# Second LayerNorm, VectorE's order around QKV, gate-up banks and the sums of the last pair, moved in a fused adaLN block

**Profiler page.** One profiled execution on the slowest core, in us unless ns is written; L12 is line 12 of the kernel. 1 busy time (PEld: TensorE's weight loads), 2 busy tenths in 40 slices (PEclk: granted clock), 3 DMA queues, 4 the chain that ended last, 5 costly groups with the idle time before them and its releaser, 6 DMA issues.

```text
span 2780.3 us, 34141 instructions
## 1 busy us (share of the span) xinstructions
PE 2141.8 (77%) x10104; PEld 1171.7 (42%) x10104; DVE 1546.4 (56%) x3292; ACT 1331.2 (48%) x2335; POOL 1136.4 (41%) x996
## 2 busy tenths in 40 slices
PE   3678776888878888888878888888878888877740
PEld 2123132444444544444454545444544545455530
DVE  5636564646574665647565665646575655453320
ACT  0464554555555555555546555455555555521100
POOL 1010115100524734273515734373516634455847
PEclk7587787999999999999989999999999999989985
DMA  3554415151725445362626344362627244335532
GB/s 110 155 133 145 71 39 131 58 116 46 176 73 129 113 109 151 77 149 73 175 62 146 96 124 137 90 150 71 165 69 161 75 127 121 84 108 160 159 91 57
DMA packets 229405, 311.36 MB, mean 112 GB/s; under 512 B 28384, under 2 KB 205024, under 8 KB 222320
## 3 DMA queue, kind: packets, MB, share of 16 engines
q1 hardware_dynamic: 95856, 137.16, 20.8%
q10 hardware_dynamic: 100096, 96.49, 11.7%
q0 software_dynamic: 33280, 75.53, 11.0%
HBM read 170.08 MB, written 138.48 MB: 111 GB/s over the span
## 4 chain that ended last, share of the span: by engine, by line
PE 51%; DVE 17%; issue 12%; POOL 10%; ACT 6%; DMA 3%; SPq 0%; DVEq 0%; POOLq 0%; ACTq 0%
PE GU L883 16%; PE S L1004 7%; PE S L1028 7%; PE S L1040 6%; PE Y L937 5%; ACT pt L744 3%; DVE pt L1265 3%; DMA gat<-ys,idx 3%; POOL gat L607 3%; DVE mx L1252 2%; PE T L904 1%; POOL on L557 1%; PE S L1088 1%; PE I L920 1%; POOL acc L624 1%
## 5 line engine op out<-in xcount | busy, mean ns | idle before, releaser
L755 ACT ACTIVATE pt<-S 128x512 f32<-128x512 f32 x1024 | 548.0, 603 | 165.6 <-PE S L1028 157.5
L883 PE MATMUL GU<-w_s,hT 128*128 x1536 | 452.2, 446 | 137.7 <-issue 111.0
L1207 DVE SCALAR_TENSOR_TENSOR ff<-ff,GU 128x256 f32<-128x256 f32 x256 | 107.4, 420 | 669.6 <-ACT ff L695 668.3
L744 ACT ACTIVATE pt<-S 128x1024 bf16<-128x1024 f32 x384 | 385.1, 1028 | 96.4 <-PE S L1004 88.5
L883 PEld LDWEIGHTS GU<-w_s,hT 128*128 128x128 f32 x1536 | 321.9, 219 | 244.9 <-issue 198.8
L1004 PE MATMUL S<-ks,qs 96*128 96x512 bf16 x1024 | 342.4, 440 | 96.3 <-ACT pt L744 49.3
L557 POOL TENSOR_TENSOR on<-on,parts 128x512 f32<-128x512 f32 x64 | 73.6, 1162 | 757.1 <-ACT parts L773 757.1
L607 POOL DMA_INDIRECT gat<-ys,idx x256 | 260.1, 1016 | 276.7 <-DMA ys<-yst 181.6
L1028 PE MATMUL S<-qs,ks 98*128 98x512 bf16 x1024 | 331.9, 402 | 43.8 <-ACT pt L755 31.8
L695 ACT ACTIVATE ff<-GU 128x256 f32<-128x256 f32 x256 | 97.9, 383 | 474.6 <-PE GU L883 474.3
L1265 DVE TENSOR_TENSOR pt<-pt 128x2048 bf16<-128x2048 bf16 (+3 forms) x384 | 316.6, 825 | 9.9
(11 more groups left out here) (167 smaller groups left out, 2999.9 us busy)
## 6 DMA issues: line engine op xcount, KB each, us to landing
ys<-yst ACTq DMA_DIRECT2D x192, 256.0 KB, 2.5
hin<-hs ACTq DMA_DIRECT2D x176, 256.0 KB
part_rows<-parts SPq DMA_DIRECT2D x64, 384.0 KB, 2.6
qs<-part_rows SPq DMA_DIRECT2D x192, 128.0 KB
ks<-part_rows SPq DMA_DIRECT2D x192, 128.0 KB
hs<-yst SPq DMA_DIRECT2D x8, 1536.0 KB, 14.3
xl<-x SPq DMA_DIRECT2D x16, 512.0 KB, 4.6
xa<-x SPq DMA_DIRECT2D x16, 512.0 KB, 3.8
```

The lines of the kernel that those rows point to most:

```text
L744: act.activation(tiles_b[e % 2][:, 2 * j:2 * j + 2, :], S4[:, lo:lo + 2, :], ACT.Copy).then_inc(s_ra, 1)
L755: act.activation(pt[:, g % 2, j, :], S[s % 3], ACT.Exp, scale=SM_SCALE).then_inc(s_ex, 1)
L883: mm = pe.matmul(GU[:, t * C:(t + 1) * C], tokens[t][c], w_s[:, bass.ds(weights_at[n][t] + c * C, C)], start=(c == 0), stop=(c == CT - 1))
```

**Timings so far.**

- median of 3 runs: 2784.41 us (2780.08 to 2790.0)
- the profiled execution's own time, and its span: 2782.14 us, 2780.3 us
- TensorE busy (mean granted clock 0.889): 2141.8 us, 77%
- VectorE busy: 1546.4 us, 56%
- ScalarE busy: 1331.2 us, 48%
- GpSimd busy: 1136.4 us, 41%
- chain that ended last: TensorE 51%, VectorE 17%, issue 12%, GpSimd 10%, ScalarE 6%, DMA 3%
- VectorE's gating waits for ScalarE's tanh: 668.3 us in all
- ScalarE's tanh waits for the gate-up product: 474.3 us in all

**Task.**

```python
def reference(x, ...):
    mod = (silu(c) @ wmod).reshape(16, 6, 1, 256)
    sa, ca, ga, sb, cb, gb = (mod[:, i] for i in range(6))
    ga, gb = (sign(g) * max(abs(g), 0.25) for g in (ga, gb))
    h = layernorm(x) * (1 + ca) + sa
    q, k, v = heads(h @ qkv_w.T + qkv_b)                  # 16 x 16 heads x 512 x 16
    q, k = rope(q), rope(k)
    x = x + ga * (softmax(q @ k.T * 16 ** -0.5) @ v @ proj_w.T + proj_b)
    h = layernorm(x) * (1 + cb) + sb
    topk_idx, topk_weight = gate(h)                       # sigmoid, 2 of 4 groups, 4 of 16 experts
    y = sum over the 4 experts of weight * (silu(h @ w_gate[e]) * (h @ w_up[e])) @ w_down[e]
    shared = (silu(h @ sw_gate) * (h @ sw_up)) @ sw_down
    return x + gb * (y + shared)
```

**Modification.**

- The second LayerNorm of a sequence leaves positions 14 and 15. Its statistics are taken in position 0 of the next iteration, its rows normalised in position 1, and its two halves turned in positions 2 and 3 (0, 1 and 2 for the last sequence), one after another through bank T in place of S2 and S3; the maxima wait for the residual alone. The projection moves to position 15, and the exponentials take six positions (3, 3, 3, 3, 2, 2 groups) in place of five.
- Around QKV, VectorE does two steps of the last fold ahead of the gating of position 6, Q's rotation there, and K's rotation and the rest of the fold in position 7. V's bias goes into the projection's bias once, and ScalarE copies V in two instructions. ScalarE also takes over the copies of turned tokens and of results in the exponentials.
- From iteration 16 on, gate-up products alternate between GU and S0, and the turn of the gated values of one step stands behind the gate-up product of the next. Positions 4 to 7 are used for routed steps there.
- For the last pair GpSimd only issues the gathers, into eight buffers in the tile rows, and VectorE multiplies and adds.

```diff
-ROWS_SLOT = (4, 8)
+ROWS_SLOT = (5, 9)
 QKV_SLOT, V_SLOT = 6, 7
-EXP_GROUPS = {8: 4, 9: 3, 10: 3, 11: 3, 12: 3}
+EXP_GROUPS = {8: 3, 9: 3, 10: 3, 11: 3, 12: 2, 13: 2}
 LN1_STATS, LN1_ROWS, LN1_TURN, LN1_SPLIT = 9, 10, (10, 11), 12
-TAIL = 13
-STACK_SLOT = (10, 13)
+TAIL, PROJ = 14, 15
+STACK_SLOT = (11, 14)
...
 
 
-    return (4, 5, 8, 9, 10, 10, 11, 12) if b < NB else (0, 1, 1, 2, 3, 3, 3, 4)
+    return (4, 5, 8, 9, 10, 10, 11, 12) if b < NB else (3, 4, 4, 4, 5, 5, 6, 6)
+
+
+def second_norm(b):
+
+    return (1, 2, 3) if b < NB else (0, 1, 2)
+
+
+def base_slots(b):
+
+    return (6, 8) if b < NB else (7, 8)
+
...
-def on_vector(b, e):
-
-    return e in EXP_GROUPS or b >= NB
+def inner_of(b, e):
+
+
+    be = (b, e) if b < NB else position_before(b, e)
+    return be if be in STEP and (be[0] >= NB) == (b >= NB) else None
+
+
+def gate_up_bank(n):
+
+    first = STEP[NB, 0]
+    return (n - first + 1) % 2 if n >= first else 0
...
+            def last_gather(j):
+
+                if j == 0:
+                    for i in range(YST):
+                        pool.wait_ge(s_yst[i], 16 * stores_of(i, PAIR_STEPS * NPAIR))
+                    scattered(pool, NPAIR - 1)
+                if j >= PT:
+                    pool.wait_ge(s_lw, j - PT + 1)
+                at = bass.IndirectOffsetOnAxis(ap=idx[:, (NPAIR - 1) % 3, j:j + 1], axis=0)
+                pool.indirect_dma_start(rows[:, j % PT, :], None, ys[(NPAIR - 1) % 2], at).then_inc(s_lgt[j % PT], 16)
+
+            def last_out(quarter):
+                seq, tiles = NB - 2 + quarter // 2, slice(quarter % 2 * 2, quarter % 2 * 2 + 2)
+                pool.wait_ge(s_lq, quarter + 1)
+                pool.wait_ge(s_out, 16 * seq + 16)
+                pool.dma_start(out_t[seq][:, tiles, :], acc[:, quarter % 2, :, :], accum_op=ALU.add) \
+                    .then_inc(s_fin[quarter % 2], 16)
...
+                    if 1 <= b <= NB and e == 0:
+                        rstd(b - 1, s_ln2, ve2, rstd2, s_rstd2)
+                    if e == LN1_STATS and b + 2 < NB:
+                        rstd(b + 2, s_ln1, ve1, rstd1, s_rstd1)
...
+                    if 1 <= b <= NB and e == second_norm(b)[2] + 1:
+                        modulate(b - 1)
...
-                    if e == LN1_STATS and b + 2 < NB:
-                        rstd(b + 2, s_ln1, ve1, rstd1, s_rstd1)
...
-                    if e == TAIL + 1 and attends:
-                        rstd(b, s_ln2, ve2, rstd2, s_rstd2)
-                    if e == TAIL + 2 and attends:
-                        modulate(b)
...
-            gathers(NPAIR - 1, range(GROUPS_G + 1))
+            for quarter in range(4):
+                for j in range(QUARTER_OPS * quarter, QUARTER_OPS * (quarter + 1)):
+                    last_gather(j)
+                if quarter:
+                    last_out(quarter - 1)
+            last_out(3)
...
-            def h_evac(b):
-
-                for c in range(CT):
-                    act.wait_ge(s_ht2, 2 * b + 2)
-                    act.activation(hf[:, c, :], S[2 + c], ACT.Identity, scale=mod(b, CB + c),
-                                   bias=mod(b, SB + c)).then_inc(s_he2, 1)
+            def h_evac(b, c):
+
+                act.wait_ge(s_ht2, 2 * b + c + 1)
+                act.activation(hf[:, c, :], T[:, :], ACT.Identity, scale=mod(b, CB + c),
+                               bias=mod(b, SB + c)).then_inc(s_he2, 1)
+
+            def v_out(n):
+                for i in range(2):
+                    act.wait_ge(s_v, 2 * n + i + 1)
+                    act.activation(v_heads[n % 2][i][:, :, :, 0:HD],
+                                   S[i].rearrange("p (t h d) -> p t h d", t=2, h=H), ACT.Copy).then_inc(s_vb, 1)
...
                     if step:
                         gate_tanh(b, e)
+                    if e == PROJ and attends:
+                        proj_evac(b, 0)
+                        proj_evac(b, 1)
...
                     for g in gs[0:1]:
                         exp_group(b, g)
+                    if b >= NB and inner:
+                        inner_out(*inner)
                     if turned is not None:
-                        if not on_vector(b, e):
+                        if b < NB:
                             tokens_out(turned)
                         load_tokens(turned + HIN)
-                    if result is not None and not on_vector(b, e):
+                    if result is not None and b < NB:
                         result_out(result)
...
                     if e == QKV_SLOT and more:
                         part_copies(b + 1, 0, 0)
-                    if step:
-                        inner_out(b, e)
+                    if e == V_SLOT and more:
+                        part_copies(b + 1, 0, 1)
+                        v_out(b + 1)
+                    if b < NB and inner:
+                        inner_out(*inner)
                     if result is not None:
                         store_result(result)
+                    if 1 <= b <= NB and e in second_norm(b)[1:]:
+                        h_evac(b - 1, second_norm(b)[1:].index(e))
...
-                    if e == QKV_SLOT and more:
-                        part_copies(b + 1, 0, 1)
                     if e == V_SLOT + 1 and more:
                         part_copies(b + 1, 1, 0)
                         part_copies(b + 1, 1, 1)
-                    if e == TAIL and attends:
-                        proj_evac(b, 0)
-                        proj_evac(b, 1)
-                    if e == TAIL + 2 and attends:
-                        h_evac(b)
...
                 else:
-                    pe.wait_ge(s_fd, 2 * n)
+                    pe.wait_ge(s_fd, 2 * n if b < NB else 2 * n - 2)
...
-                        mm = pe.matmul(GU[:, t * C:(t + 1) * C], tokens[t][c],
+                        mm = pe.matmul(gate_ups[gate_up_bank(n)][:, t * C:(t + 1) * C], tokens[t][c],
...
+            def turn_h2(n, c):
+
+                pe.wait_ge(s_ln2, LN_STEPS * (n + 1))
+                turn_bank_free()
+                turn_half(rows[:, TT * (n % 2):TT * (n % 2) + TT, :], T[:, :], c, s_ht2)
+                turned["second"] = CT * n + c + 1
...
                     if step:
                         gate_up(b, e)
+                    if b >= NB and inner:
+                        turn_inner(*inner)
...
                     if e == TAIL and attends:
                         times_v(b, GRP - 1)
+                    if e == PROJ and attends:
+                        projection(b, 0)
+                        projection(b, 1)
...
-                    if e == TAIL and attends:
-                        projection(b, 0)
                     if 1 <= b <= NB and e == logits_back:
                         logit_transposes(b - 1)
-                    if step:
-                        turn_inner(b, e)
+                    if b < NB and inner:
+                        turn_inner(*inner)
+                    if 1 <= b <= NB and e in second_norm(b)[1:]:
+                        turn_h2(b - 1, second_norm(b)[1:].index(e))
...
-                    if e == TAIL and attends:
-                        projection(b, 1)
-                    if e == TAIL + 1 and attends:
+                    if e == PROJ and attends:
                         pe.wait_ge(s_ae, 2 * b + 2)
                         back_transposes(hf, S[2:4], s_at)
-                    if e == TAIL + 2 and attends:
-                        pe.wait_ge(s_ln2, LN_STEPS * (b + 1))
-                        for c in range(CT):
-                            turn_half(rows[:, TT * (b % 2):TT * (b % 2) + TT, :], S[2 + c], c, s_ht2)
...
-            def fold(b, e):
+            def fold(b, e, steps=range(FOLD_STEPS)):
 
                 k = steps_of_folds * b + FOLD_STEPS * e
                 tiles = tiles_b[e % 2]
-                dve.wait_ge(s_ra, ring_act * b + FOLDED * (e + 1))
-                n = N
-                for step in range(FOLD_STEPS - 1):
-                    n //= 2
+                if 0 in steps:
+                    dve.wait_ge(s_ra, ring_act * b + FOLDED * (e + 1))
+                for step in steps:
+                    n = N >> min(step + 1, FOLD_STEPS - 1)
+                    if step == FOLD_STEPS - 1:
+                        break
                     if step:
                         dve.wait_ge(s_fo, k + step)
                     dve.tensor_tensor(tiles[:, :, 0:n], tiles[:, :, 0:n], tiles[:, :, n:2 * n],
                                       ALU.max).then_inc(s_fo, 1)
+                if FOLD_STEPS - 1 not in steps:
+                    return
...
+            def last_weigh(j):
+
+                t, k = divmod(j, TOPK)
+                quarter, got, total = t // 2, rows[:, j % PT, :], acc[:, t // 2 % 2, t % 2, :]
+                w = wk[:, (NPAIR - 1) % 3, j:j + 1]
+                dve.wait_ge(s_lgt[j % PT], 16 * (j // PT + 1))
+                if k == 0:
+                    dve.wait_ge(s_fin[quarter % 2], 16 * (NB - 2 + quarter // 2))
```

(145 more changed lines are left out.)

10 lines of the change are left out of this document (3 added, 7 removed).

**Estimate beforehand.** TensorE was taken to set the pace at 77% of the span, losing time to waits on a chain. From 2784 us, 112 (body), 37 (end sums) and 15 (second bank) were subtracted: 2620 us, range 2560 to 2690.

**Effect.** New time over old: 0.9479, so faster.

| | before | after |
|---|---|---|
| median | 2782.51 us (2780.08 to 2790.0, 4 runs) | 2638.53 us (2634.52 to 2643.53, 4 runs) |
| ratio, 95% interval | | 0.9479 [0.9454, 0.9504] |
| span of the profiled execution | 2780.3 us | 2632.7 us |
| last instruction of the last residual starts | 2444.3 us | 2356.5 us |
| TensorE busy, mean granted clock | 2141.8 us, 0.889 | 2116.5 us, 0.907 |

What follows compares the result with a forecast made beforehand.

Steps and rivals of the forecast that it cites:

- The sums at the end: Behind the last product: with sums on VectorE, GpSimd only issues gathers and stores; 86 us become 47 plus some 2, 37 less.
- The second gate-up bank: Routed steps just ahead of the end: half the 1.10 us wait for turned tokens goes in some 40 steps; 15 us counted.
- The body: Sequences' chain: LayerNorm and gating waits plus slow product, up to 13.6 us a sequence; 7.5 counted over 15 sequences, 112 us.
- a LayerNorm wait of 5.1 us: In one sequence TensorE waits 5.08 us for the second LayerNorm's rows; running it beside the next maxima removes this.
- a gating wait of 6.9 us: TensorE waits 6.90 us while VectorE folds, rotates K and gates; splitting the last fold around the gating removes this.
- 1.6 us of a slow product: Gate-up product behind the LayerNorm wait runs 3.62 us against 1.99 at the end; up to 1.6 us a sequence to gain.
- The factor of a little over a half: Of 13.6 us a sequence 7.5 counted, since work stays, ScalarE takes over copies and the chain to the residual remains.
- The way to the other side: LayerNorm's wait and turns hold up score banks in dense maxima: 7 us a sequence, 106 lost; 2838 us. Slower: chance 0.03.

**Why the prediction was nearly right, and which of its terms was too large.**

The changed kernel took 2638.5 us, 144 us less than the kernel before (ratio 0.9479 [0.9454, 0.9504]); 2620 us with a range of 2560 to 2690 were forecast.

The main cause is the order in which VectorE works around the Q, K and V products (QKV). Before, VectorE did the whole last fold (a fold takes the larger of the two halves of a row of scores, again and again, until the maximum is left) and K's rotation ahead of the gating of an expert step. TensorE waited 6 to 7 us for that gating in 15 sequences, and the QKV stretch ran at a lower granted clock (0.82 against 0.97 in the sequence shown). With the old order alone put back the changed kernel took 2710.5 us, 72 us more, half of the whole gain. With the last pair's sums alone back on GpSimd it took 2677.7 us, 39 us more, and with a single gate-up bank and the turn in its own position 2655.8 us, 17 us more. The second LayerNorm's place was measured in a layout with five positions for the exponentials: 2622.9 us with it among the maxima, 2642.9 us with it in its old place, 20 us. These four make 148 us of 144, but the sum leaves out the sixth position of the exponentials, whose median went the other way by 16 us. The LayerNorm's move and the sixth position together are 2642.9 - 2638.5 = 4 us, too little to tell from nothing. Counted so, the parts make 132 us, and the other 12 us belong to what was not tried alone or to the way the parts meet.

Point by point:

- **The sums at the end: 37 us forecast, 39 us measured.** The argument was that GpSimd, which issued 32 gathers and did all multiplying and adding, would be left with 1.28 us a gather and four stores. The stretch went from 86.1 to 47.8 us. VectorE's sums fit between the landings, 0.35 or 0.48 us each.
- **The second gate-up bank: 15 us forecast, 17 us measured.** A routed step took 4.87 to 4.9 us with one bank and in most steps 4.5 us with two. Half of the 1.1 us wait for the turned tokens was counted as gained, and in most steps 0.5 to 0.6 us of it are left.
- **The body: 112 us forecast, 88 us measured up to the last residual.** Here the step failed that counted a LayerNorm wait of 5.1 us, a gating wait of 6.9 us and 1.6 us of a slow product as to be had in each sequence, 13.6 us, and booked 7.5 of it. From the first residual to the last 85 us were won, 5.7 us a sequence: 11.2 us in each of the first three intervals, where no routed steps run, and 4.3 us in the twelve behind them. The long gating waits did go, and so did the waits for the rows by name, but two things ate into the term.
  - *A new wait for K's rotation.* The prediction named K's rotation as a part of what VectorE did too early, and not who would wait for it once it came later. ScalarE's copy of Q's remainder moved behind the turned tokens of position 7; GpSimd's remainder and VectorE's rotation of K stood behind it (63.0 us of waits), and TensorE waited 47.5 us for the third score product. With that copy alone moved back to position 6 the kernel took 2580.6 us, 58 us less, and VectorE's 63.0 us of waits were 6.3. The run with the old order had this copy in position 6 too, so the two differ in VectorE's order alone: without the new wait that order is worth 2710.5 - 2580.6 = 130 us, 8.7 us a sequence, the 6.9 us of waiting and the slow clock with it.
  - *The second LayerNorm's wait was read from one sequence.* The sequence read had 5.08 us; all sixteen together had 57.2 us, 3.6 us each. Nine were 1.4 to 1.6 us, and the longest, 13.2 us, came from GpSimd's scatters and stayed.
  - *The LayerNorm's new place was not priced.* There, two GpSimd instructions of the LayerNorm ran beside VectorE's folds: one fold took 2.73 us in place of 0.69, the next 2.45 us in place of 0.42. These 4.1 us in each of 15 sequences are the 60 us by which the folds grew. The waits for VectorE's maxima went from 20.8 to 62.1 us (14.7 us of them the long wait, which had stood with the rows). In the maxima of the eleven middle sequences TensorE was idle for 123 us before the whole change and 119 us after it. With five positions in both kernels, the LayerNorm's move won 18 us in the three intervals ahead of the routed steps, as busy time at a higher granted clock, and nothing that can be told in the eleven with routed steps.
- **Luck.** The factor of a little over a half had no term of its own for either of these. It covered a wait that nobody had named (58 us) and a LayerNorm term that gave at most 20 us, while the order around QKV alone was worth more than its waits. The total came within 19 us in part because these errors cancel.
- **The way to the other side** was that the LayerNorm among dense maxima would hold up the banks and lose 7 us a sequence. A loss there was real, but it came through VectorE's folds and not through the turns, which cost 1.2 us a sequence (two of 0.60 us). Where routed steps run it was about as large as the gain and did not go beyond it.

What stays open: the copies that moved from VectorE to ScalarE in the exponentials and V's bias folded into the projection's were not tried alone. Behind the last residual 59.8 us were won, of which the sums account for 38 us and the second bank for 15 us (314.5 and 290.8 us from there to the end, against 276.2); the other 7 us were not traced. Whether the sixth position of the exponentials costs 16 us can't be told at this accuracy (2622.9 against 2638.5 us, intervals that touch).

**What to carry to other kernels.**

When work is moved later to shorten a wait, follow its result to every reader and write down who will now wait for it: here one ScalarE copy that came a position too late cost 58 us of 130. Size a repeated wait by its total over its count, not by one sequence of the timeline, and price its new place too: 3.6 us a sequence were taken from a place at rest, and 4.1 us were added to the folds of the new one. If one long wait has another cause than the rest (here GpSimd's scatters), leave it out. At the end of this kernel, where nothing else runs, a plain sum of instruction times was good to 2 us.

**What the runs showed of the hardware.**

The same folds on VectorE (384 bf16 maxima of two tiles) took 759 ns each with the second LayerNorm in its old place and 915 ns with it among the maxima; GpSimd's multiplication of the rows (128x1024) went from 2355 to 2885 ns in the same move. The changed kernel's timeline shows how. Four folds in a row, each half as wide as the one before, take 2.7 us elsewhere (1.21, 0.69, 0.42 and 0.29 us). Here they took 7.32 us, while both of GpSimd's operations on the rows ran; below, the first three folds each by itself, then GpSimd:

```profile
1185.67 1.75 DVE L1351 TENSOR_TENSOR pt<-pt 128x2048 bf16<-128x2048 bf16 x1
...
1187.46 2.73 DVE L1351 TENSOR_TENSOR pt<-pt 128x1024 bf16<-128x1024 bf16 x1
...
1190.22 2.45 DVE L1351 TENSOR_TENSOR pt<-pt 128x512 bf16<-128x512 bf16 x1
...
1186.30 3.33 POOL L605 TENSOR_TENSOR rows<-rows,both 128x1024 f32<-128x1024 f32 x1
...
1189.72 2.67 POOL L608 TENSOR_TENSOR rows<-rows,both 128x1024 f32<-128x1024 f32 x1
```

The second fold needs 0.69 us by itself and ends 0.55 us after GpSimd's first operation; the third needs 0.42 us and ends 0.28 us after GpSimd's second. It is so in all 15 sequences with folds at this place: 2.72 to 2.73 us and 2.45 to 2.46 us, with the same distances to 0.01 us. The other way round, GpSimd's first operation ends 2.2 us after the end of the first fold each time, however early it began (2.4 to 3.3 us long, 2.36 by itself). So, to within the 0.14 us by which the folds end early, each of these instructions waits for the rest of the other engine's before it makes headway, and a fold beside a long GpSimd instruction costs its own time and what is left of that one. The Trainium skill, "SBUF — State Buffer", section "SBUF: two separate sides", states that VectorE and GpSimd share a pair of ports under "an exclusive lock" that the one that starts first holds for its whole instruction, while the other engine is blocked, and that a VectorE instruction with two inputs in SBUF is concerned when GpSimd's reads SBUF. The trace agrees: both are of this kind, and the ends above are those of instructions that stood blocked and not of instructions that ran slower throughout. No run here varied the kind of the instructions.

TensorE's granted clock followed its waits: 0.82 in the QKV slice with 7.8 us of idle time, 0.97 in the same slice with 0.7 us. A wait taken away there was worth more than its own length, 8.7 us for 7.1 us of idle time.
